# First layer norm of an embedding, attention and mixture-of-experts kernel: whole-bank copy by ScalarE, statistics from SBUF, normalising on GpSimd

**Profiler page.** How to read it: one execution, slowest core, us unless ns; L and a number is a source line. 1 busy time by engine, 2 the same in 40 slices (tenths; PEclk the granted TensorE clock), 3 DMA queues, 4 the chain that set the end, 5 groups by cost and what they waited for, 6 DMA issues and landing times.

```text
span 2149.1 us, 67671 instructions
## 1 busy us (share of the span) xinstructions
PE 1922.7 (89%) x19065; PEld 1660.7 (77%) x19065; DVE 1402.8 (65%) x6352; ACT 1349.5 (63%) x4709; POOL 1406.3 (65%) x2164
## 2 busy tenths in 40 slices
PE   4998868999999999999878878877999999999985
PEld 3777756777777777777666666666999999999974
DVE  5777676777777777777654454544666666666655
ACT  2555357888888888888755555563555555555531
POOL 5777506777777777777656676775555655656544
PEclk7999969999999999999998998998999999999998
DMA  8899699961000000000021111111222222222258
GB/s 185 164 174 178 126 423 419 420 244 57 0 0 0 0 0 0 0 0 0 1 88 45 48 52 45 51 51 54 68 68 69 68 68 69 67 69 69 67 173 297
DMA packets 159491, 213.42 MB, mean 99 GB/s; under 512 B 28400, under 2 KB 128556, under 8 KB 149804
## 3 DMA queue, kind: packets, MB, share of 16 engines
q1 hardware_dynamic: 140166, 172.54, 27.5%
q0 software_dynamic: 18944, 38.60, 5.5%
q10 hardware_dynamic: 320, 1.54, 0.3%
HBM read 91.62 MB, written 120.98 MB: 99 GB/s over the span
## 4 chain that ended last, share of the span: by engine, by line
PE 62%; DVE 19%; issue 8%; DMA 4%; ACT 3%; POOL 2%; DVEq 1%; SPq 0%; POOLq 0%; ACTq 0%
PE bank L1664 12%; PE bank L1683 11%; PE bank L581 6%; DVE work L1110 5%; PE bank L859 4%; PE bank L877 4%; PE bank L866 4%; DVE region L1110 3%; PE bank L1362 3%; PE bank L813 3%; PE bank L1372 3%; PE bank L788 3%; DMA xT<-routed_rows 2%; PE bank L803 2%; ACT xT L1415 2%
## 5 line engine op out<-in xcount | busy, mean ns | idle before, releaser
L1743 POOL DMA_INDIRECT routed_rows<-xT x300 | 346.6, 1155 | 248.5 <-DVE xT L1730 155.5
L1693 ACT ACTIVATE xT<-bank,xT 128x128 f32<-128x128 f32 x1200 | 342.1, 368 | 258.1 <-PE bank L1664 258.1
L1706 DVE COPY xT<-region 128x1028 f32 x302 | 214.1, 709 | 222.2 <-issue 208.7
L1610 POOL DMA_INDIRECT slot_rows<-xT,work x284 | 275.4, 970 | 126.7 <-issue 81.6
L1664 PE MATMUL bank<-xT 128*128 128x128 f32 x2408 | 333.4, 282 | 0.0
L1683 PE MATMUL bank<-xT 128*128 128x128 f32 x2400 | 317.0, 275 | 0.0
L1664 PEld LDWEIGHTS bank<-xT 128*128 128x128 f32 x2408 | 293.4, 192 | 9.4
L1683 PEld LDWEIGHTS bank<-xT 128*128 128x128 f32 x2400 | 292.2, 192 | 0.0
L975 POOL TENSOR_SCALAR work<-work 128x128 f32<-128x128 f32 x512 | 179.2, 372 | 84.2 <-DVE work L1116 84.2
L975 POOL TENSOR_SCALAR region<-region,work 128x128 f32<-128x128 f32 x512 | 179.2, 372 | 78.5 <-DVE work L1116 78.5
L534 POOL COPY work<-region 32x1792 f32<-32x1792 f32 x48 | 167.4, 3488 | 66.3 <-DMA region<-in_x_dram 52.1
(11 more groups left out here) (265 smaller groups left out, 4181.8 us busy)
## 6 DMA issues: line engine op xcount, KB each, us to landing
slot_rows<-region SPq DMA_DIRECT2D x73, 1040.0 KB, 22.4
region<-in_x_dram SPq DMA_DIRECT2D x192, 196.0 KB
xT<-slot_rows SPq DMA_DIRECT2D x302, 65.0 KB
xT<-routed_rows SPq DMA_DIRECT2D x17, 1024.0 KB, 8.3
region<-in_L_ffn_re_w_dram SPq DMA_DIRECT2D x32, 256.0 KB, 5.8
routed_rows<-xT POOLq DMA_INDIRECT x300
slot_rows<-xT,work POOLq DMA_INDIRECT x284, 2.3
out_dram<-xT SPq DMA_DIRECT2D x17, 256.0 KB, 5.4
```

The lines of the kernel that those rows point to most:

```text
L1610: nc.gpsimd.indirect_dma_start(slot_rows, bass.IndirectOffsetOnAxis(ap=send_to[q][:, j, k:k + 1], axis=0), send[q][:, j, k, :], None).then ...
L1693: nc.scalar.activation(act_r[u % 2][:, k, :], bank[2 + u % 2][:, k * 128:(k + 1) * 128], ACT.Gelu, bias=tile_w[u % 3][:, 2 * HIDDEN + k:2 ...
L1706: nc.vector.tensor_copy(tile_w[c % 3].unsqueeze(1), expert_w[:, bass.ds(e, 1), :]).then_inc(w_ready, 1)
L1743: nc.gpsimd.indirect_dma_start(routed_rows, bass.IndirectOffsetOnAxis(ap=y_to[u], axis=0), y_row[u], None).then_inc(y_sent[u], 16)
```

**Starting point.**

| what | value |
|---|---|
| median of 3 runs | 2147.52 us (2142.78 to 2154.62) |
| profiled execution, its own time | 2150.91 us |
| span of its trace | 2149.1 us |
| mean granted TensorE clock | 0.958 |
| TensorE matmuls busy (PE) | 1922.7 us, 89% |
| VectorE busy (DVE) | 1402.8 us, 65% |
| ScalarE busy (ACT) | 1349.5 us, 63% |
| GpSimd busy (POOL) | 1406.3 us, 65% |
| first turn of the first norm starts | 266.18 us |
| last turns back of the first norm start | 313.84 us |
| first product of attention starts | 315.77 us |
| granted TensorE clock, 286 to 298 us | 0.62 |

**Reference program.**

```python
def _layernorm(x, axis=-1, eps=1e-05):
    m = jnp.mean(x, axis=axis, keepdims=True)
    v = jnp.var(x, axis=axis, keepdims=True)
    return (x - m) / jnp.sqrt(v + eps)
...
    h = _L0_tok_ref(x, L0_tok_W, L0_tok_b, L0_tok_class_token, L0_tok_pos_embed)      # [64, 65, 128]
    h = jnp.concatenate([h, _L0_txt_ref(x_txt, L0_txt_p)], axis=1)                    # [64, 142, 128]
    h = h + _L0_attn_ref(_layernorm(h, axis=-1), ...)      # the norm that the change is about
    h = h + _L0_ffn_ref(_layernorm(h, axis=-1), ...)
```

**Modification.** ScalarE copies each turned group, now a whole bank, from PSUM to a ring of four SBUF buffers `raw`. VectorE makes the statistics from `raw`, and makes the scales of a group after the statistics of the next. GpSimd normalises all four tiles, from `raw` to one of three `x_tok`. The turned groups have four banks, the turned-back ones banks 4 and 5, so that banks 6 and 7 are attention's alone. The buffers move behind attention's `xs` and `qk` in `work`; GpSimd stages images 0 and 1 when the first group is done, and clears the pads behind that; `qk_fill` of image 0 no longer waits for the last copy to `xT`, which is waited for before its third part.

```diff
-        TURN_AHEAD = 3
-        def in_bank(g, j):
-            return bank[2 * (g % TURN_AHEAD) + j // 2][:, j % 2 * 128:(j % 2 + 1) * 128]
+        TURN_BANKS, RAW, NORMED, SMALL = 4, 4, 3, 3
-        x_tok = [work[:, b * NT * 128:(b + 1) * NT * 128] for b in range(2)]
+        XS_QK = 2 * (MAIN + 32) + 16 * SEQ
+        x_tok = [work[:, XS_QK + b * NT * 128:XS_QK + (b + 1) * NT * 128] for b in range(NORMED)]
+        RAW_AT = XS_QK + NORMED * NT * 128
+        raw = [work[:, RAW_AT + b * NT * 128:RAW_AT + (b + 1) * NT * 128] for b in range(RAW)]
...
         def norm1_pe(pe):
             def turn(g):
-                if g >= TURN_AHEAD:
-                    pe.wait_ge(n1_normed, by_act(g - TURN_AHEAD))
-                    pe.wait_ge(n1_dnormed, by_dve(g - TURN_AHEAD))
+                if g >= TURN_BANKS:
+                    pe.wait_ge(n1_raw, g - TURN_BANKS + 1)
...
             for g in range(NGROUPS):
+                if g + TURN_BANKS < NGROUPS:
+                    turn(g + TURN_BANKS)
                 back(g)
-                if g + TURN_AHEAD < NGROUPS:
-                    turn(g + TURN_AHEAD)
...
         def norm1_dve(dve):
             def stats(g):
-                dve.wait_ge(n1_turned, g + 1)
+                dve.wait_ge(n1_raw, g + 1)
                 for j in n1_tiles(g):
-                    nc.vector.bn_stats(stats_n[:, g % 2, j, :], in_bank(g, j)).then_inc(n1_stats, 1)
+                    nc.vector.bn_stats(stats_n[:, g % SMALL, j, :], raw[g % RAW][:, j * 128:(j + 1) * 128]).then_inc(n1_stats, 1)
...
-            def normalise(g):
-                for j in n1_tiles(g)[2:]:
-                    nc.vector.tensor_scalar(x_tok[g % 2][:, j * 128:(j + 1) * 128], in_bank(g, j),
-                                            rstd_n[:, g % 2, j:j + 1], shift_n[:, g % 2, j:j + 1], ALU.mult, ALU.add).then_inc(n1_dnormed, 1)
             def scales(g):
+                if g >= SMALL:
+                    dve.wait_ge(n1_normed, n1_count(g - SMALL))
                 dve.wait_ge(n1_sd, g + 1)
...
-                dve.wait_ge(n1_scaled, g + 1)
             stats(0)
             for g in range(NGROUPS):
-                scales(g)
                 if g + 1 < NGROUPS:
                     stats(g + 1)
-                normalise(g)
+                scales(g)
+
+        def norm1_pool(pool):
+            for g in range(NGROUPS):
+                pool.wait_ge(n1_scaled, g + 1)
+                if g >= NORMED:
+                    pool.wait_ge(n1_back, g - NORMED + 1)
+                for j in n1_tiles(g):
+                    nc.gpsimd.tensor_scalar(x_tok[g % NORMED][:, j * 128:(j + 1) * 128], raw[g % RAW][:, j * 128:(j + 1) * 128],
+                                            rstd_n[:, g % SMALL, j:j + 1], shift_n[:, g % SMALL, j:j + 1], ALU.mult, ALU.add).then_inc(n1_normed, 1)
 
         def norm1_act(act):
+            def keep(g):
+                n = len(n1_tiles(g))
+                act.wait_ge(n1_turned, g + 1)
+                if g >= RAW:
+                    act.wait_ge(n1_normed, n1_count(g - RAW))
+                nc.scalar.copy(raw[g % RAW][:, 0:n * 128], bank[g % TURN_BANKS][:, 0:n * 128]).then_inc(n1_raw, 1)
...
+            keep(0)
+            keep(1)
             for g in range(NGROUPS):
                 n = len(n1_tiles(g))
-                act.wait_ge(n1_var, g * NT + n)
-                nc.scalar.activation(sd_n[:, g % 2, 0:n], meanvar_n[:, g % 2, 0:n, 1], ACT.Sqrt, bias=eps_col[:, :]).then_inc(n1_sd, 1)
-                if g:
-                    put(g - 1)
-                act.wait_ge(n1_scaled, g + 1)
-                for j in n1_tiles(g)[:2]:
-                    nc.scalar.activation(x_tok[g % 2][:, j * 128:(j + 1) * 128], in_bank(g, j), ACT.Identity,
-                                         scale=rstd_n[:, g % 2, j:j + 1], bias=shift_n[:, g % 2, j:j + 1]).then_inc(n1_normed, 1)
+                act.wait_ge(n1_var, n1_count(g))
+                nc.scalar.activation(sd_n[:, g % SMALL, 0:n], meanvar_n[:, g % SMALL, 0:n, 1], ACT.Sqrt, bias=eps_col[:, :]).then_inc(n1_sd, 1)
+                if g + 2 < NGROUPS:
+                    keep(g + 2)
+                if g >= 2:
+                    put(g - 2)
+            put(NGROUPS - 2)
             put(NGROUPS - 1)
...
             qk_fill(pe, 0, 0)
             qk_fill(pe, 0, 1)
+            pe.wait_ge(n1_done, NGROUPS)
             pe.wait_ge(qk_ev, 1)
             qk_fill(pe, 0, 2)
...
-            nc.gpsimd.memset(xT[:, TOKENS:], 0.0).then_inc(pad_ready, 1)
-            pool.wait_ge(n1_done, NGROUPS)
+            pool.wait_ge(n1_done, 1)
             stage(0, slice(0, SEQ))
             stage(1, slice(SEQ, 2 * SEQ))
+            pool.wait_ge(n1_done, NGROUPS)
+            nc.gpsimd.memset(xT[:, TOKENS:], 0.0).then_inc(pad_ready, 1)
```

More of the change, by code:

```diff
@@ L624, in build @@
         NT = 4
-        TURN_AHEAD = 3
-        def in_bank(g, j):
-            return bank[2 * (g % TURN_AHEAD) + j // 2][:, j % 2 * 128:(j % 2 + 1) * 128]
+        TURN_BANKS, RAW, NORMED, SMALL = 4, 4, 3, 3
         NGROUPS = -(-TILES // NT)
-        x_tok = [work[:, b * NT * 128:(b + 1) * NT * 128] for b in range(2)]
-        at_n = 2 * NT * 128
-        stats_n = work[:, at_n:at_n + 2 * NT * 6].rearrange("p (b t c) -> p b t c", b=2, c=6)
-        meanvar_n = work[:, at_n + 48:at_n + 48 + 2 * NT * 2].rearrange("p (b t c) -> p b t c", b=2, c=2)
@@ L634, in build @@
[L634 to L641, removed]
@@ L643, in by_dve, with small @@
-        def by_dve(g):
-            return sum(len(n1_tiles(h)[2:]) for h in range(g + 1))
+        XS_QK = 2 * (MAIN + 32) + 16 * SEQ
+        x_tok = [work[:, XS_QK + b * NT * 128:XS_QK + (b + 1) * NT * 128] for b in range(NORMED)]
+        RAW_AT = XS_QK + NORMED * NT * 128
+        raw = [work[:, RAW_AT + b * NT * 128:RAW_AT + (b + 1) * NT * 128] for b in range(RAW)]
+        small_n = [RAW_AT + RAW * NT * 128]
+        def small(n):
+            a = work[:, small_n[0]:small_n[0] + n]
+            small_n[0] += n
+            return a
@@ new lines, in build @@
+        stats_n = small(SMALL * NT * 6).rearrange("p (b t c) -> p b t c", b=SMALL, c=6)
+        meanvar_n = small(SMALL * NT * 2).rearrange("p (b t c) -> p b t c", b=SMALL, c=2)
+        sd_n, rstd_n, shift_n = (small(SMALL * NT).rearrange("p (b t) -> p b t", b=SMALL) for _ in range(3))
+        n1_turned, n1_raw, n1_stats, n1_var, n1_sd, n1_rs, n1_scaled, n1_normed, n1_back, n1_done = (sem(n) for n in (
+            "n1_turned", "n1_raw", "n1_stats", "n1_var", "n1_sd", "n1_rs", "n1_scaled", "n1_normed", "n1_back", "n1_done"))
@@ L646, in n1_tiles, with n1_count @@
         def n1_tiles(g):
             return range(min(NT, TILES - g * NT))
+        def n1_count(g):
+            return sum(len(n1_tiles(h)) for h in range(g + 1))
         def norm1_pe(pe):
             def turn(g):
-                if g >= TURN_AHEAD:
-                    pe.wait_ge(n1_normed, by_act(g - TURN_AHEAD))
-                    pe.wait_ge(n1_dnormed, by_dve(g - TURN_AHEAD))
+                if g >= TURN_BANKS:
+                    pe.wait_ge(n1_raw, g - TURN_BANKS + 1)
                 for j in n1_tiles(g):
@@ L655, in turn @@
                     t = g * NT + j
-                    last = nc.tensor.transpose(in_bank(g, j), hT[:, t * 128:(t + 1) * 128], ident[:, :])
+                    last = nc.tensor.transpose(bank[g % TURN_BANKS][:, j * 128:(j + 1) * 128], hT[:, t * 128:(t + 1) * 128], ident[:, :])
                 last.then_inc(n1_turned, 1)
             def back(g):
-                pe.wait_ge(n1_normed, by_act(g))
-                pe.wait_ge(n1_dnormed, by_dve(g))
+                pe.wait_ge(n1_normed, n1_count(g))
@@ L664, in back @@
                 for j in n1_tiles(g):
-                    last = nc.tensor.transpose(bank[6 + g % 2][:, j * 128:(j + 1) * 128], x_tok[g % 2][:, j * 128:(j + 1) * 128], ident[:, :])
+                    last = nc.tensor.transpose(bank[4 + g % 2][:, j * 128:(j + 1) * 128], x_tok[g % NORMED][:, j * 128:(j + 1) * 128], ident[:, :])
                 last.then_inc(n1_back, 1)
-            for g in range(TURN_AHEAD):
+            for g in range(TURN_BANKS):
                 turn(g)
             for g in range(NGROUPS):
+                if g + TURN_BANKS < NGROUPS:
+                    turn(g + TURN_BANKS)
@@ L670, in norm1_pe @@
                 back(g)
-                if g + TURN_AHEAD < NGROUPS:
-                    turn(g + TURN_AHEAD)
         def norm1_dve(dve):
             def stats(g):
-                n = len(n1_tiles(g))
-                dve.wait_ge(n1_turned, g + 1)
+                dve.wait_ge(n1_raw, g + 1)
                 for j in n1_tiles(g):
-                    nc.vector.bn_stats(stats_n[:, g % 2, j, :], in_bank(g, j)).then_inc(n1_stats, 1)
-                dve.wait_ge(n1_stats, g * NT + n)
+                    nc.vector.bn_stats(stats_n[:, g % SMALL, j, :], raw[g % RAW][:, j * 128:(j + 1) * 128]).then_inc(n1_stats, 1)
@@ L681, in stats @@
```

(28 more changed lines are left out.)

**Effect.** Change in run time: -0.6%.

| | before | after |
|---|---|---|
| median time | 2147.91 us (2138.52 to 2154.62, 12 runs) | 2134.99 us (2127.73 to 2140.32, 12 runs) |
| ratio, 95% interval | | 0.994 (0.9927 to 0.9953) |
| span of the trace | 2149.1 us | 2136.4 us |
| first turn of the norm | 266.18 us | 265.17 us |
| first turn back | 271.09 us | 271.16 us |

The median fell by 12.9 us. From here on, "the stage" is the time from the first turn of the norm to the first product of attention: 49.59 us before, 35.47 us after, 14.1 us less. The gain splits into three terms: the 17 groups between the first and the last turns back took 42.75 us and now take 28.78 us (14.0 us less); the first turn back comes 5.99 us behind the first turn and not 4.91 us (1.1 us more); the last step to attention takes 0.70 us and not 1.93 us (1.2 us less).

The account below looks back on a forecast made before the run. Bound: first norm's loop through VectorE and its square-root wait. 18 groups x (2.51 - 1.8) = 12.8 us less, about 2 us pipeline cost, about 1.5 us back from staging; stated sum about 12.5 us less, 2135 us, range 2129 to 2143.

Parts of the forecast that it names:

- the old period: First norm, 2.5 us a group: a loop of VectorE's tail and its wait for the square root, PE and ScalarE hanging from it.
- The order: VectorE in the first norm: turned around, so that the square root passes under the next statistics; no size of its own.
- the early staging: End of the norm: staging image 0 before the last copy gives back about 1.5 us ahead of the first attention product.
- Which engine sets the group: First norm after the change: VectorE, about 1.75 us of its own work with small gaps, sets the group.
- GpSimd was taken to need 1.55 us: First norm: four normalising operations of 0.37 us on GpSimd, as in attention, about 1.55 us a group.
- the forecast of 1.8 us: First norm: a group should take 1.8 us, by VectorE with PE near it, against 2.51 us before.
- near the limit: First norm: PE issues its eight turns in about 1.8 us at the low clock, near VectorE's pace.
- The deeper pipeline: First norm: a copy, a statistics step and slower normalising of the last group cost about 2 us once.
- The groups: First norm: 18 groups, each falling from 2.51 to 1.8 us, 12.8 us less.
- The other side: First norm: SBUF sharing slows both by half, GpSimd to 2.3 us and VectorE to 2.6 us; time 2150 us.

**Why the prediction was right.**

**The time.** 2135 us was forecast from 12.5 us less, and 2134.99 us was measured, 12.9 us less. The place of the gain is the one forecast: the first norm, a stage by itself, went from 2.51 to 1.72 us in a group, and shortened from 49.6 to 35.5 us, and what follows merely started earlier. The closeness of the number is partly luck, since several terms were off and nearly cancelled (below).

**What held the group before.** The forecast read the old period as VectorE's: its work on a group and its wait for the square root, with TensorE and ScalarE hanging from it. The trace shows another loop: TensorE's four turns back (1.1 us at the low clock, which it had for some 38 of the stage's 49.6 us), ScalarE's copy of them to `xT` (0.58 us), ScalarE's normalising (0.72 us up to the next turns back), together 2.5 us with the small gaps. VectorE alone needed 2.24 us, with the square root hidden under its own normalising; the square root came late because ScalarE was late. The forecast named neither this loop nor TensorE's clock as a part of it. The time came out right because the change breaks both loops: ScalarE copies to `xT` a group later and normalises nothing, and VectorE loses its normalising. That is the main cause: the loop of 2.5 us is gone, and GpSimd's four operations, 0.43 us apart, set the group at 1.72 us.

**What each part gave.** In the changed kernel, with the normalising put back on ScalarE and VectorE, the stage took 40.8 us and a group 2.09 us; with the old order put back on VectorE the stage took 40.6 us and a group 2.00 us. So GpSimd gives the last 5.3 us and the order 5.1 us, each with the other in place. The order had been forecast to count because it hides the square root, and in the changed kernel it does, since VectorE has no normalising left to hide it under. In the kernel before, the same reordering left a group at 2.50 us at the low clock; its stage was 3.8 us shorter, but in a trace with nine groups turned back at the full clock where the other has two, and how much of it is the clock's can't be told from one trace of each. What is common to all changed kernels (the later copy to `xT`, the tiles read from SBUF, the deeper buffers, the early staging) makes up the rest; of these only the staging was tried by itself, and gave 1.2 us. That the later copy is the part that counts is read from ScalarE's waits, of which the 1 us ahead of each copy is gone with the normalising on either engine, and was not shown by a run of its own. At the full clock the kernel before would have taken about 2.24 us for a group (an estimate, from VectorE's work in its two groups there), so that some 4.6 us of the 14.0 us gained between the first and the last turns back (17 x 0.27 us) would not have been there to gain.

**Which engine sets the group.** Forecast was VectorE, with 1.75 us. It was GpSimd, busy 12.00 of 12 us, with 1.72 us. Both engines were mis-sized, in opposite directions. GpSimd was taken to need 1.55 us, from attention's operation of 372 ns; but that one multiplies by a scalar from SBUF and adds a constant, while the norm's reads two scalars from SBUF and took 442 ns. With the second made a constant it took 377 ns and the group 1.53 us. VectorE was summed from busy times plus gaps (1.61 us and some); its operations overlap when none has to wait, and its chain, measured in that same run, is 1.53 us. That GpSimd's error brought it to where VectorE had been put made the forecast of 1.8 us a good one, by luck.

**TensorE.** It was held to be near the limit, with 1.8 us at the low clock. At the low clock that holds: from 271 to 276 us, at a granted clock of 0.50, it was busy 4.84 of 5 us and turned the groups in 1.71 to 1.76 us. But the low clock did not stay. Between 286 and 298 us the kernel after was granted 0.97, where it was 0.62 before, four turns back take 0.66 and not 1.09 us, and TensorE is busy 6.3 of 12 us, far from any limit.

**The ends.** The deeper pipeline was to cost about 2 us and cost 1.1 us; the early staging was to give about 1.5 us and gave 1.2 us. The groups were to give 12.8 us and gave 14.0 us. (The forecast's terms add up to 12.3 us and not quite to 12.5.) The stage gained 14.1 us against 12.5 forecast, and the median of the whole 12.9 us; the interval of the ratio, 10 to 16 us, holds all three.

**The other side.** GpSimd and VectorE slowing each other by half in SBUF did not happen. The statistics took 276 ns each from SBUF beside a full GpSimd, and 276 ns with the normalising back on ScalarE and VectorE and GpSimd idle for nearly all of it. GpSimd's operation took 377 ns with one scalar from SBUF beside a VectorE that hardly waited, against 372 ns in attention. Only one small operation of VectorE showed it, as told below.

**What to carry to other kernels.**

When a loop between engines is slower than any engine in it, follow the chain of waits around it before you name the engine that sets it: here the obvious wait, VectorE's for the square root, was a consequence, and the loop ran through the other two engines. Count an engine's chain from start to start and not by summed busy time. Treat "which engine does it" and "in what order" as two levers, and try each alone in both kernels: here each was worth about 5 us in the changed kernel, and the order showed nothing in the old one at the same clock. To price an operation on another engine, take a row with the same operands, down to whether its scalars are constants or read from memory. Where single executions scatter more than the change is worth, measure the stage in the trace, between two events that both kernels have, and compare groups at the same granted clock.

**What the runs showed of the hardware.**

A GpSimd `tensor_scalar` on 128x128 float32 took 442 ns with two scalars read from SBUF, and 377 ns with one of them a constant, everything else alike.

TensorE's four turns back of 128x128 float32 took 0.66 us at a granted clock of 1.00 and 1.1 us at 0.50. Where they lay on the loop (the kernel before with VectorE's order changed) a group took 2.50 us at the low clock; with the normalising back on two engines it took 2.09 us, and in the changed kernel 1.71 to 1.76 us, at either level.

VectorE's `scalar_tensor_tensor` on 128x4, which reads two tensors from SBUF, slowed beside a busy GpSimd (minimum, median, maximum in ns). With GpSimd not normalising its median was 161 or 162 ns, in either order of VectorE's work and with its tiles in PSUM or SBUF. Before, with GpSimd idle:

```profile
L694 DVE SCALAR_TENSOR_TENSOR work<-work x18: 161/161/165, 268.8 to 311.7; 128x4 f32<-128x4 f32 x17, 128x3 f32<-128x3 f32 x1
```

and after:

```profile
L688 DVE SCALAR_TENSOR_TENSOR work<-work x18: 161/192/404, 269.1 to 297.0; 128x4 f32<-128x4 f32 x17, 128x3 f32<-128x3 f32 x1
```

VectorE's statistics, with one input, did not (276 ns with GpSimd normalising and without). This agrees with what the Trainium skill says in "GPSIMD Engine Reference", section "Key points": GpSimd shares its SBUF interfaces with VectorE and contends with VectorE instructions that have two SBUF inputs or run in a two-port mode. In the changed kernel it cost nothing, since VectorE had 0.19 us to spare in each group.

VectorE's `tensor_scalar` on 128x128 took 398 ns with its tensor in PSUM (the kernel before) and 345 ns with it in SBUF (the changed kernel with the normalising put back).
